# Graph layers with half the features spilled: where the first spilled step's loads are issued

### Which function is being tuned?

```python
def conv(h, i):                                   # three times, i = 0, 1, 2
    msg = h[src] * edge_weight[:, None]
    agg = segment_sum(msg, dst, num_segments=N)
    return agg @ W_rel[i] + b_rel[i] + h @ W_root[i]

h = x
for i in range(2):
    h = relu(conv(h, i))
x = layernorm(x + conv(h, 2))

group = clip(edge_type // 10, 0, 2)               # a fourth, typed layer
msg = sum over g of (group == g)[:, None] * (x[src] @ W[g] + b[g])
out = segment_sum(msg, dst); deg = max(count of dst, 1)
x = layernorm(x + relu(out / deg[:, None]))
```

### What was edited?

In layers 1 and 2 the features of steps 26 and 27 are loaded at the layer's beginning into the two buffers of `feat_t`, and not in step 26; step 25 and 26 issue no feature load. In the last layer the residual of step 26 is loaded in step 25. For steps 25 and 26 to have numbers of their own, the first loop ends a body earlier: it has five bodies (steps 2 to 21), and steps 22 to 27 are written out, in all layers and on every engine that walks them. RES_STEPS stays 26, and the second loop keeps its three bodies.

```diff
-RES_BODIES = 6
-RES_STEPS = DRAIN + RES_BODIES * BODY
-LOOPED = (STEPS - GATHER_LEAD) // BODY
+RES_STEPS = 26
 RES_GROUPS = 2 * RES_STEPS
+FIRST_SPILLED = (RES_STEPS - 1, RES_STEPS)
...
-def walk(engine, step):
+def walk(engine, step, edge=DRAIN):
-    for m in range(DRAIN):
+    bodies = (RES_STEPS - 1 - edge) // BODY
+    for m in range(edge):
         step(At(0, m, BODY))
-    with engine.Fori(0, RES_BODIES) as i:
+    with engine.Fori(0, bodies) as i:
         for c in range(BODY):
-            step(At(i, DRAIN + c, BODY, True))
-    for m in range(RES_STEPS, RES_STEPS + DRAIN):
-        step(At(RES_BODIES, m - RES_BODIES * BODY, BODY))
-    behind = RES_STEPS + DRAIN - (RES_BODIES + 1) * BODY
-    with engine.Fori(RES_BODIES + 1, LOOPED) as i:
+            step(At(i, edge + c, BODY, True))
+    first = RES_STEPS + edge
+    for m in range(edge + bodies * BODY, first):
+        step(At(m // BODY, m % BODY, BODY))
+    bodies = (STEPS - GATHER_LEAD - first) // BODY
+    with engine.Fori(first // BODY, first // BODY + bodies) as i:
         for c in range(BODY):
-            step(At(i, behind + c, BODY))
-    for m in range(LOOPED * BODY + behind, STEPS + DRAIN):
+            step(At(i, first % BODY + c, BODY))
+    for m in range(first + bodies * BODY, STEPS + edge):
         step(At(m // BODY, m % BODY, BODY))
...
-                    load_features(l, At(0, 0, BODY))
+                    if l:
+                        for m in FIRST_SPILLED:
+                            load_features(l, At((m + 1) // BODY, (m + 1) % BODY, BODY))
+                    else:
+                        load_features(l, At(0, 0, BODY))
...
                             if not b:
-                                if l and isinstance(m.n, int) and m.n == RES_STEPS:
-                                    load_features(l, m)
-                                load_features(l, m.plus(1))
-                                if l == LAYERS and isinstance(m.n, int) and m.n == RES_STEPS:
-                                    load_residual(l, m)
+                                if not (l and isinstance(m.n, int) and m.n in FIRST_SPILLED):
+                                    load_features(l, m.plus(1))
                                 if not (l < LAYERS and isinstance(m.n, int) and m.n == 0):
                                     load_residual(l, m.plus(1))
```

### What does the profiler show before the change?

How to read it: one execution, slowest core, us unless ns; L and a number is a source line. 1 busy time by engine, 2 the same in 40 slices (tenths; PEclk the granted TensorE clock), 3 DMA queues, 4 the chain that set the end, 5 groups by cost and what they waited for, 6 DMA issues and landing times.

```text
span 1454.4 us, 34083 instructions
## 1 busy us (share of the span) xinstructions
PE 1195.4 (82%) x6476; PEld 863.5 (59%) x6476; DVE 996.4 (69%) x3893; ACT 726.3 (50%) x1674; POOL 836.5 (58%) x1153
## 2 busy tenths in 40 slices
PE   0699999999669998888478886777569999989994
PEld 0588888788448886666355554555425555545554
DVE  2466665565646564454369997888617999999997
ACT  0244443222124442222148886777724777777776
POOL 5776665661177776661377765563076666665620
PEclk9999999999879999999789998999869999999995
DMA  2699999999668888999689999999625777789996
GB/s 70 175 299 302 302 305 311 359 378 355 232 184 280 279 277 295 375 393 363 227 244 338 343 340 311 363 374 385 222 80 160 211 210 210 210 260 283 288 283 204
DMA packets 293053, 402.99 MB, mean 277 GB/s; under 512 B 43478, under 2 KB 202838, under 8 KB 292970
## 3 DMA queue, kind: packets, MB, share of 16 engines
q10 hardware_dynamic: 87120, 266.66, 49.5%
q1 hardware_dynamic: 180538, 83.68, 21.5%
q0 software_dynamic: 25312, 51.78, 13.1%
HBM read 222.78 MB, written 179.16 MB: 276 GB/s over the span
## 4 chain that ended last, share of the span: by engine, by line
PE 30%; DMA 17%; DVE 15%; issue 14%; ACT 7%; ACTq 4%; POOL 4%; SPq 3%; DVEq 1%; POOLq 0%
PE ps_node L1243 8%; PE ps_node L1234 8%; PE ps_pair L1266 7%; DVE ln_stats L981 6%; DMA feat_t<-spill 5%; ACT kept L1453 4%; POOL gather_ring L639 4%; DMA win<-edge_rows 3%; ACT rows L1453 3%; DVE ps_pair L949 3%; DMA win<-plain_rows 2%; DMA edge_rows<-edge_out 2%; DVE ln_mv L992 2%; PE ps_pair L1211 2%; PE ps_pair L1202 2%
## 5 line engine op out<-in xcount | busy, mean ns | idle before, releaser
L639 POOL DMA_INDIRECT gather_ring<-h,src_ring x588 | 566.8, 964 | 239.5 <-issue 146.0
L1243 PEld LDWEIGHTS ps_node<-place,win 128*128 128x128 f32 x1764 | 289.8, 195 | 196.8 <-issue 177.3
L1243 PE MATMUL ps_node<-place,win 128*128 128x171 f32 (+1 forms) x1764 | 314.6, 314 | 46.5 <-DMA win<-plain_rows 45.5
L1399 ACT ACTIVATE next_t<-ps_node,rel_bt 128x512 f32<-128x512 f32 x294 | 199.9, 680 | 249.1 <-PE ps_node L1243 207.9
L923 DVE TENSOR_SCALAR place<-iota_row,window_node,window_weight 128x171 f32<-128x171 f32 (+1 forms) x882 | 281.3, 374 | 0.4
L962 DVE COPY rows<-ps_pair 128x512 f32<-128x512 f32 x196 | 135.3, 691 | 186.7 <-PE ps_pair L1266 181.6
L1234 PE MATMUL ps_node<-feat_t,root_w 128*128 128x512 f32 x380 | 202.6, 615 | 63.5 <-DMA feat_t<-spill 58.5
L1453 ACT ACTIVATE rows<-resid,ln_shift,ln_rstd 128x128 f32<-128x128 f32 x576 | 235.7, 481 | 24.4 <-issue 23.4
L639 POOL DMA_INDIRECT gather_ring<-in_x,src_ring x196 | 187.8, 958 | 71.5 <-issue 57.0
L1266 PE MATMUL ps_pair<-rel_w,next_t 128*128 128x128 f32 x1568 | 207.0, 275 | 4.2 <-ACT next_t L1399 4.2
L1266 PEld LDWEIGHTS ps_pair<-rel_w,next_t 128*128 128x128 f32 x1568 | 196.6, 191 | 5.6 <-ACT next_t L1399 4.7
(11 more groups left out here) (111 smaller groups left out, 1133.2 us busy)
## 6 DMA issues: line engine op xcount, KB each, us to landing
h<-rows ACTq DMA_DIRECT2D x121, 512.0 KB
win<-plain_rows SPq DMA_DIRECT2D x588, 64.0 KB
edge_rows<-edge_out ACTq DMA_DIRECT2D x98, 264.0 KB
feat_t<-in_x_t ACTq DMA_DIRECT2D x49, 512.0 KB
plain_rows<-gather_ring ACTq DMA_DIRECT2D x98, 256.0 KB
resid<-in_x ACTq DMA_DIRECT2D x49, 512.0 KB
out_x<-rows ACTq DMA_DIRECT2D x49, 512.0 KB
spill<-next_t ACTq DMA_DIRECT2D x46, 512.0 KB
```

The source lines that it names most:

```text
L639: pool.indirect_dma_start(out=gather_ring[:, k.slot(4), j, 0:D], out_offset=None, in_=h_tabs[l][:, :], in_offset=bass.IndirectOffsetOnAxis ...
L1243: op = pe.matmul(bank[:, lo:hi], rows_j[:, 0:D], place_j, start=False, stop=(j == kind.count - 1))
L1399: act.activation(next_t[:, g.slot(4), :], ps_node[b][:, :], func, bias=rel_bt[:, l:l + 1]).then_inc(s_next, 1)
```

### How long did it take before?

| what | value |
|---|---|
| the profiled execution's own time | 1456.28 us |
| span of its profile | 1454.4 us |
| TensorE matmuls busy | 1195.4 us (82%) |
| VectorE busy | 996.4 us (69%) |
| ScalarE busy | 726.3 us (50%) |
| GpSimd busy | 836.5 us (58%) |
| mean DMA rate | 277 GB/s |
| chain that ended last | TensorE 30%, DMA 17%, VectorE 15%, issue 14% |

### Did it help?

The kernel now needs 1.1% less time.

The changed kernel took 1447.43 us, the median of four runs (1439.92 to 1453.3), beside 1460.55 us of the kernel before (median of four, 1457.24 to 1475.45); the ratio is 0.9886, with a 95% interval of 0.9842 to 0.993. That interval is a gain of 10 to 23 us; the medians differ by 13.1. The profiled execution took 1439.92 us (span 1437.8), the fastest of the four, and that of before 1456.28.

What follows compares the result with a forecast made beforehand. The prediction took layer 1 after the stall as bound by DMA and layer 2 as partly bound by VectorE. Gains of 4, 6 and 1.5 us summed to about 11.5 us, giving 1446.5 us, between 1439 and 1457 us.

Steps and rivals of the forecast that it cites:

- three terms: Gains kept: 4 us in layer 1, 6 us in layer 2 and 1.5 us in the last layer, about 11.5 us in all.
- The rival: Follow-up alternative: the steps written out on every engine make the gain, ratio 0.989 with them alone; no chance given.
- The first step: At step 26, local stalls go: about 7 us in layer 1, 9.5 in layer 2, 1.6 in the last layer, 18 in all.
- Layer 1 keeps at most about 6 us, 4 taken: Layer 1's end gains about 2.7 us from 1 MB less plus 3.6 us of idle DMA capacity; 4 us taken.
- The bound: Layer 1 gains at most about 6 us at its end, since it runs at the DMA limit after the stall.
- The 1 MB less is worth 2.7 us in layer 1: At layer 1's end 1 MB is no longer moved, worth about 2.7 us at 395 GB/s.
- Layer 2 keeps 6 of 9.5 us: Layer 2, partly bound by VectorE, keeps 6 us of the 9.5 us local stall.
- The last layer gives 1.5 us, the written-out steps nothing: Last layer gains 1.5 us from the residual's stall; four more steps written out in each layer get no time.
- The other side: Longer code loaded by every engine and early loads delaying first gathers and windows cost more: about 1463 us; no separate chance.

### Why was the prediction right, and where its terms were off?

The main cause: the two feature loads of steps 26 and 27, the first whose features come from DRAM, no longer start in the step that needs them. With these loads alone moved to the head of layers 1 and 2, and loop and residual as before, the kernel took 1449.11 us against 1463.49 (ratio 0.9901, 0.9859 to 0.9944); with the written-out steps alone it took 1461.73 us (ratio 0.9975, 0.9938 to 1.0012, which may be no difference). The rival, that the written-out code makes the gain, falls, as the moved loads give nearly all of it without that code; by its interval the code may still gain up to 9 us or lose 2. The predicted 1446.5 us stands beside 1447.43; that it came so near is in part luck. The predicted gain of 11.5 us was taken off 1457.86, and the kernel before took 1460.55 beside the changed one; and two of the three terms were too small:

| stretch | old order | early load | gain | predicted |
|---|---|---|---|---|
| layer 1, step 25 to 48 | 151.47, 157.23, 152.09 | 145.58, 145.22, 145.93 | 8.0 | 4 |
| layer 2, step 25 to 48 | 157.60, 155.96, 162.04 | 152.04, 154.58, 153.77, 151.36 | 5.6 | 6 |
| last layer, step 21 to 26 | 37.72, 38.95 | 34.58, 34.61, 34.65, 34.62, 34.62 | 3.7 | 1.5 |

(us, from the profiled runs of the kernels that had each order, one run each; in layers 1 and 2 from ScalarE's first eviction to `next_t` in the one step to that in the other; gains are differences of means; the run with extra reads in layer 1 is left out of that row. In the last layer "old" is old loop and old residual.) The sum is 17.3 us, or 15.5 without the run of 157.23; the ratio of 0.9886 is 16.6 us of 1460.55, and the medians differ by 13.1.

- **The first step: local stalls of 7 us in layer 1, 9.5 in layer 2 and 1.6 in the last layer go.** Right: TensorE's wait of 5.80 us in layer 1 and 8.47 us in layer 2 and VectorE's 1.57 us in the last layer are not in the changed kernel's timeline, and TensorE's return where the loads go back into step 26 (6.24 and 6.79 us). From step 25 to step 26 layer 1 took 12.4 to 12.9 us with the old order and 4.6 to 4.7 with the early loads, 8.0 less on average; layer 2 took 12.0 to 13.7 and 5.4 to 5.7, 7.3 less, so its 9.5 was 2 too large. After the wait of layer 1 the clock was low: a pair of matmuls took 2.05 us, the granted clock was 0.56 until the next such pair, and that one took 1.02. The Trainium skill's page "TensorE: Matmul & The Clock Gate" says in Part 1 that an idle array falls to half of 2.4 GHz; the ratio of these rows agrees.
- **Layer 1 keeps at most about 6 us, 4 taken.** The bound was nearly right, and the 4 below it was too small: the gain was 8.0, or 6.2 without the run of 157.23 (steps written out, loads in step 26). The bound added 2.7 us, for 1 MB less to move in that stretch, to 3.6 us of idle DMA time, read from 12 us around the stall (share 0.70). Cutting the stretch at step 26 tells more. In the other two runs with the old order the 22 steps behind took 139.09 and 139.39 us, with the early loads 140.66 to 141.26: of some 8 us that went at the stall, 1.7 came back. The rate there was 368 to 370 GB/s in all five. What differs is the bytes left to move, 51.2 and 51.4 MB against 51.9 to 52.1, since during the stall other transfers had got ahead (from step 25 to step 26 GpSimd ran 11 gathers in the kernel before, and 5 in the changed one): by estimate 0.7 / 0.369 = 1.9 us. In the run of 157.23 these steps took 144.31 us at 357 GB/s, and no row says why; whether layer 1 keeps 6.2 or 8.0 stays open.
- **The 1 MB less is worth 2.7 us in layer 1.** Not shown. A load one step ahead, which moves the 1 MB in that stretch again, took 146.47 us there in its one run, only 0.9 more than the early loads. Four reads of 512 KB in layer 1 that nobody uses, added to the changed kernel, made the stretch 5.9 us longer, as 2.1 MB at that rate would, but the spill writes stood behind them in ScalarE's queue.
- **Layer 2 keeps 6 of 9.5 us.** The size was right (5.6), out of two terms that were both too large: 7.3 us went at the stall and not 9.5, and 1.7 came back and not 3.5. The 22 steps behind the stall took 143.88 to 148.81 us with the old order and 145.63 to 149.17 with the early loads, though, so the 1.7 is not clear of the spread. VectorE was named as the partial limit; no run shows that it is. The rows show full DMA engines before and after (share 0.97 to 1.01, 340 to 357 GB/s), and 55.1 MB moved with the old order against 54.0. At 353 GB/s that difference is 1.1 / 0.353 = 3.1 us, over half the gain if the bytes set the pace. The load one step ahead kept the bytes in that stretch (54.7 MB) and took 155.78 us there, 2.8 more than the mean of the early loads; that is one run, in a stretch that spreads by 3 us. The spread goes with the granted clock: the early loads took 151.36 and 152.04 us at 0.94, and 153.77 and 154.58 at 0.91 and 0.92; which of the two follows the other is not shown.
- **The last layer gives 1.5 us, the written-out steps nothing.** Both were too small. Steps 21 to 25 of that layer took 29.04 and 29.11 us in the old loop and 27.7 to 27.8 us written out, 1.3 us less. The wait for the residual was also not the 1.57 us of the one trace: with the same loop and the same late residual, and only the features moved, VectorE stood 2.68 us. With the steps written out and the residual late it stood 2.91 us, and 37.71 us went from step 21 to step 26, against 34.6 with the residual a step ahead.
- **The other side, that longer code and early loads cost 5 us.** It did not come: instruction loads rose from 0.87 to 1.00 MB, the ratio with the written-out steps alone was 0.9975, the first eviction of layer 1 came 29.7 to 31.3 us behind the last of layer 0 with either order, and layer 1 from step 0 to step 25 stayed at 132.9 to 135.7 us.

From step 25 to step 48 layers 1 and 2 moved 340 to 372 GB/s. The Trainium skill's page "DMA: Bandwidth & Descriptors", section "Where 436 GB/s comes from", puts the limit between DRAM and one core at about 358 GB/s, half of what a stack gives to two cores. Here one core ran alone: layer 2 stayed below that figure, with 340 to 357, and layer 1 ran above it with the loads moved ahead, at 365 to 372 over some 146 us.

What stays open: whether the head of the layer is a better place than one step ahead. From step 25 to step 48 the head was 0.9 us shorter in layer 1 and 2.8 in layer 2, but the kernel with the load one step ahead took 1442.71 us (ratio 0.984, 0.9771 to 0.9909), and the intervals overlap.

### What carries over to other kernels?

Where a loop's buffer source changes, look at the first step behind the change: a load that is started a step ahead everywhere else may start there in the step that needs it. Before taking off from such a stall what "comes back later" because the DMA engines are full, ask how many bytes they got ahead with while the consumer stood: these are what the changed kernel still has to move behind that point. In layer 1 that was about 0.7 MB by estimate, and of some 8 us 1.7 came back in two of three runs with the old order, where the prediction had taken off 3. And a wait measured once may be little more than half of what it is in another run with the same loop and the same late load (1.57 and 2.68 us).

### What did the runs show that was not expected?

In the last layer, where VectorE has little idle time (busy 27.41 of 29.04 us in steps 21 to 25 of the kernel before), the loop itself was visible. VectorE's timeline of the kernel before at the end of a body of four steps, beside the changed kernel's written-out steps:

```profile
1196.45 0.69 DVE L1027 SCALAR_TENSOR_TENSOR resid<-ps_node,kept 128x512 f32<-128x512 f32 x1
...
1200.40 0.69 DVE L1027 SCALAR_TENSOR_TENSOR resid<-ps_node,kept 128x512 f32<-128x512 f32 x1 [0.39 <-issue]
...
1204.02 0.69 DVE L1027 SCALAR_TENSOR_TENSOR resid<-ps_node,kept 128x512 f32<-128x512 f32 x1
```

```profile
1265.95 0.66 DVE L1028 SCALAR_TENSOR_TENSOR resid<-ps_node,kept 128x512 f32<-128x512 f32 x1
...
1269.39 0.66 DVE L1028 SCALAR_TENSOR_TENSOR resid<-ps_node,kept 128x512 f32<-128x512 f32 x1
...
1272.84 0.66 DVE L1028 SCALAR_TENSOR_TENSOR resid<-ps_node,kept 128x512 f32<-128x512 f32 x1
```

At the body's end, every eighth group, VectorE waits 0.39 us for nothing that the profile shows, and the same operation takes 0.69 us in the loop and 0.66 us written out. Groups are 3.44 us apart in these written-out steps; in the old loop, from its second body on, they are 3.56 to 3.62 apart within a body and 3.95 to 4.01 at its end. The changed kernel still has this loop, with a body less, and there the wait at a body's end was 0.53 us and not 0.39; no row says why.
